# First product of tile q+2 and second product of tile q in one TensorE pass, two matmuls to one, with 128 stationary columns in every second product

### What does this kernel compute?

```python
x = x + 0.5 * ffn(layernorm(x))      # 8 experts, one for each token
x = x + ssm(layernorm(x))            # a linear recurrence over the tokens, 128 complex states
x = x + 0.5 * ffn(layernorm(x))

def ffn(x):                          # D = 256, F = 1024, E = 8
    logits = x @ Wr                  # the largest picks the expert e of the token
    h = gelu(x @ W1[e] + b1[e], approximate=False)
    return max(softmax(logits)) * (h @ W2[e] + b2[e])
```

### Which lines change?

TensorE gets one function, `products(first_of, second_of)`, for the first product of tile q+2 and the second of tile q: for each of the eight blocks f it issues three times two matmuls of the first product and one of the second. The second product always takes all 128 columns of h as stationary, and all 128 rows of its PSUM bank. The transposes of tile q+3 stand in the middle of the pass. The waits are now made by half pass. ScalarE and VectorE take their lists in the order that goes with it, one half of the gelus and of the splits of h at a time; the first result is later, and the split of x for tile q+3 is the last item of VectorE's turn. The helpers behind `COLUMNS` go.

```diff
 ScalarE
                 norm(2)
+                gelu(0, 0)
+                gelu(0, 1)
+                high_x(2)
+                gelu(1, 0)
                 for q in range(NT):
-                    (both halves of the gelus of tile q)
-                    if q + 2 < NT:
-                        high_x(q + 2)
+                    if q + 1 < NT:
+                        gelu(q + 1, 1)
                     if q + 3 < NT:
                         norm(q + 3)
+                        high_x(q + 3)
+                    if q + 2 < NT:
+                        gelu(q + 2, 0)
 VectorE
                 split_x(0)
                 if ph == 1:
                     low_part(5, 1)
-                    low_part(6, 1)
                 split_x(1)
                 if ph == 1:
+                    low_part(6, 1)
                     low_part(7, 1)
-                split_h(0)
+                split_x(2)
+                split_h(0, 0)
+                split_h(0, 1)
                 for q in range(NT):
-                    if q + 2 < NT:
-                        split_x(q + 2)
                     if q + 1 < NT:
-                        split_h(q + 1)
+                        split_h(q + 1, 0)
+                    if q >= 1:
+                        result(q - 1)
+                    if q + 1 < NT:
+                        split_h(q + 1, 1)
                     if q + 3 < NT:
                         expert_of(q + 3)
-                    result(q)
+                        split_x(q + 3)
                     ...
+                result(NT - 1)
 TensorE
+                PARTS = ((0, 0, 0), (0, 0, 1), (0, 1, 0), (0, 1, 1), (1, 0, 0), (1, 1, 0))
+
+                def products(first_of, second_of, meanwhile=None):
+
+                    if first_of is not None:
+                        pe.wait_ge(s["xt"], first_of + 1)
+                        w1, n_cols, x = weight_at[first_of], width(first_of), xts[first_of % 2]
+                    if second_of is not None:
+                        if second_of >= 2:
+                            pe.wait_ge(s["o_chain"], second_of - 1)
+                        if second_of == 0 and ph == 1:
+                            pe.wait_ge(w_lo, NW)
+                        w2, rows, h = weight_at[second_of], slice(0, P), hs[second_of % 2]
+                        out_of = bank[4 + second_of % 2][rows, 0:D]
+                    for half in range(2):
+                        fs = range(4 * half, 4 * half + 4)
+                        w1_of, w2_of = {}, {}
+                        if first_of is not None:
+                            acc = bank[2 * (first_of % 2) + half]
+                            if first_of >= 2:
+                                pe.wait_ge(s["gelu"], first_of * 2 - 3 + half)
+                            ...
+                            for a in w1_of.values():
+                                pe.lower_ap(a, for_matmul_weights=True)
+                        if second_of is not None:
+                            pe.wait_ge(s["hsplit"], second_of * 2 + half + 1)
+                            ...
+                            for a in w2_of.values():
+                                pe.lower_ap(a)
+
+                        def first(f, k):
+                            ...
+                            wpart, d, xpart = PARTS[k]
+                            last = pe.matmul(acc[:, f % 4 * P:f % 4 * P + n_cols], w1_of[f, wpart, d], x[:, xpart, d, 0:n_cols],
+                                             start=(k == 0), stop=(k == 5))
+                            ...
+
+                        def second(f, k):
+                            ...
+                            hpart, wpart = ((0, 0), (0, 1), (1, 0))[k]
+                            last = pe.matmul(out_of, h[:, hpart, f, rows], w2_of[f, wpart], start=(f == 0 and k == 0),
+                                             stop=(f == FC - 1 and k == 2))
+                            ...
+
+                        for f in fs:
+                            for k in range(3):
+                                first(f, 2 * k)
+                                first(f, 2 * k + 1)
+                                second(f, k)
                         if half == 0 and meanwhile is not None:
                             turn_tile(meanwhile)
 
-                product1(0, w, meanwhile=1)
+                products(0, None, meanwhile=1)
+                products(1, None, meanwhile=2)
                 for q in range(NT):
-                    if q + 1 < NT:
-                        w_next = weights_of(q + 1)
                     if q + 2 < NT:
-                        turn_tile(q + 2)
-                    if q + 1 < NT:
-                        product1(q + 1, w_next)
-                    product2(q, w)
-                    w = w_next
+                        weight_at[q + 2] = weights_of(q + 2)
+                    products(q + 2 if q + 2 < NT else None, q, meanwhile=q + 3 if q + 3 < NT else None)
+                    del weight_at[q]
```

More of the change, by code:

```diff
@@ L61 @@
 BETWEEN = (NJ + 2, NT - 1)
-COLUMNS = (NJ + 3, NJ + 3)
 class Chain:
@@ L181, in macaron @@
         xts = [view(10240 + k * 256, 2, DC, P, dt=F16) for k in range(2)]
-        outcols = [view(6912 + k * D, DC, P) for k in range(2)]
         xs = view(0, NJ, RW)
@@ L227, in macaron @@
         a_nb = sem("a_nb")
-        cols_done = sem("cols_done")
-        cols_out = sem("cols_out")
         a_t = sem("a_t")
@@ L272, in width @@
             return P if slot(q) < NJ else STEP * (NT - slot(q))
[L274 to L280, removed]
         def in_slot(k):
@@ L591, in high_x, with gelu @@
                     act.activation(xts[q % 2][:, 0, :, 0:width(q)], src, ACT.Copy, scale=xscale[:, bass.ds(e, 1)]).then_inc(s["xt_hi"], 1)
[L593 to L598, removed]
+                def gelu(q, half):
+                    e = experts[q]
+                    act.wait_ge(s["m1"], q * 2 + half + 1)
+                    if q >= 2:
+                        act.wait_ge(s["hsplit"], q * 2 - 3 + half)
+                    for f in range(half * 4, half * 4 + 4):
+                        src = bank[2 * (q % 2) + half][:, (f % 4) * P:(f % 4) * P + width(q)]
+                        last = act.activation(hb[q % 2][:, f, 0:width(q)], src, ACT.Gelu,
+                                              bias=b1t[:, bass.ds(e * FC + f, 1)], scale=inv1[:, bass.ds(e, 1)])
+                    last.then_inc(s["gelu"], 1)
                 norm(0)
@@ L949, in split_x, with split_h @@
                         .then_inc(s["xt"], 1)
-                def split_h(q):
+                def split_h(q, half):
                     sc = hscale[:, bass.ds(experts[q], 1)]
-                    if by_columns(q - 2):
-                        dve.wait_ge(cols_done, nth_by_columns(ph, q - 2))
-                    elif q >= 2:
+                    if half == 0 and q >= 2:
                         dve.wait_ge(s["m2"], q - 1)
[L958 to L966, removed]
+                    f = slice(4 * half, 4 * half + 4)
+                    dve.wait_ge(s["gelu"], q * 2 + half + 1)
+                    of = slice(0, width(q))
+                    dve.tensor_scalar(hs[q % 2][:, 0, f, of], hb[q % 2][:, f, of], sc, None, ALU.mult) \
+                        .then_inc(s["h_hi"], 1)
+                    dve.wait_ge(s["h_hi"], q * 2 + half + 1)
+                    dve.scalar_tensor_tensor(hs[q % 2][:, 1, f, of], hb[q % 2][:, f, of], sc,
+                                             hs[q % 2][:, 0, f, of], ALU.mult, ALU.subtract).then_inc(s["hsplit"], 1)
                 def result(q):
@@ L993, in ffn @@
                     low_part(5, 1)
-                    low_part(6, 1)
                 split_x(1)
                 if ph == 1:
+                    low_part(6, 1)
                     low_part(7, 1)
-                split_h(0)
+                split_x(2)
+                split_h(0, 0)
+                split_h(0, 1)
                 for q in range(NT):
-                    if q + 2 < NT:
-                        split_x(q + 2)
-                    if by_columns(q - 1):
+                    if q + 1 < NT:
+                        split_h(q + 1, 0)
+                    if q >= 1:
                         result(q - 1)
                     if q + 1 < NT:
-                        split_h(q + 1)
+                        split_h(q + 1, 1)
                     if q + 3 < NT:
                         expert_of(q + 3)
-                    if not by_columns(q):
-                        result(q)
+                        split_x(q + 3)
                     if ph == 1:
@@ L1244, in weights_of @@
                     return pe.snap(pe.value_load(eid[0:1, slot(q):slot(q) + 1], min_val=0, max_val=E - 1) * (2 * WB))
-                def product1(q, w, meanwhile=None):
-                    pe.wait_ge(s["xt"], q + 1)
-                    n_cols = width(q)
-                    for half in range(2):
[L1251 to L1266, removed]
@@ new lines, in ffn @@
```

(71 more changed lines are left out.)

### Where does the old version spend its time?

The page is one execution under the profiler, slowest core; times in us unless marked ns, Lnnn a source line. Parts: engine busy times, 40 slices in busy tenths (PEclk is TensorE's granted clock), DMA queues, the critical chain, the costliest instruction groups (busy, mean ns, idle before and its releaser), DMA issues.

```text
span 616.2 us, 18693 instructions
## 1 busy us (share of the span) xinstructions
PE 558.5 (91%) x6548; PEld 515.4 (84%) x6548; DVE 466.7 (76%) x1001; ACT 410.1 (67%) x966; POOL 287.2 (47%) x326
## 2 busy tenths in 40 slices
PE   6992158999999999999999989699999999999996
PEld 5992047999999999999977768589999999999996
DVE  5778997888887888777849995766776666676664
ACT  3898977676677777676355753277667776766763
POOL 0024075655565554652263141555555555555532
PEclk9999999999999999999999986799999999999999
DMA  7999012211111121121081113111111111212110
GB/s 248 369 372 376 25 26 97 61 46 54 54 49 53 40 46 44 45 54 29 25 267 69 69 69 121 37 37 57 51 53 52 45 54 36 54 46 46 51 30 15
DMA packets 34873, 51.94 MB, mean 84 GB/s; under 512 B 6747, under 2 KB 27933, under 8 KB 34528
## 3 DMA queue, kind: packets, MB, share of 16 engines
q1 hardware_dynamic: 24800, 31.93, 15.2%
q0 software_dynamic: 9984, 18.83, 11.5%
HBM read 37.98 MB, written 14.59 MB: 85 GB/s over the span
## 4 chain that ended last, share of the span: by engine, by line
PE 76%; DVE 10%; issue 5%; DMA 4%; POOL 3%; SPq 1%; ACT 0%; POOLq 0%; ACTq 0%; DVEq 0%
PE banks L1263 30%; PE banks L1285 11%; PE banks L1287 11%; PE banks L1286 11%; PE banks L1196 4%; PE banks L1238 3%; DVE weights_arena L1122 2%; PE banks L1168 2%; DMA weights_arena<-x_after_ffn 2%; POOL weights_arena L424 1%; DMA recf<-records,sorti 1%; DVE weights_arena L1119 1%; DVE weights_arena L1103 1%; PE banks L1395 1%; DVE weights_arena L1131 1%
## 5 line engine op out<-in xcount | busy, mean ns | idle before, releaser
L617 ACT ACTIVATE weights_arena<-banks,b1t,inv 128x128 f32<-128x128 f32 (+7 forms) x624 | 220.1, 459 | 31.3 <-PE banks L1263 31.1
L1263 PE MATMUL banks<-weights_arena 128*128 128x128 f16 (+7 forms) x3744 | 206.9, 214 | 1.1 <-DVE weights_arena L948 1.0
L1263 PEld LDWEIGHTS banks<-weights_arena 128*128 x3744 | 199.9, 98 | 3.2 <-issue 2.1
L1285 PE MATMUL banks<-weights_arena 128*128 (+7 forms) x624 | 170.3, 273 | 0.2 <-issue 0.2
L1286 PE MATMUL banks<-weights_arena 128*128 (+7 forms) x624 | 170.1, 273 | 0.0
L1287 PE MATMUL banks<-weights_arena 128*128 (+7 forms) x624 | 170.1, 273 | 0.0
L962 DVE TENSOR_SCALAR weights_arena<-weights_arena,hscale 128x512 f16<-128x512 f32 (+5 forms) x156 | 74.3, 476 | 76.3 <-ACT weights_arena L617 75.6
L965 DVE SCALAR_TENSOR_TENSOR weights_arena<-weights_arena,hscale 128x512 f16<-128x512 f32 (+5 forms) x156 | 109.8, 704 | 5.6
L591 ACT ACTIVATE weights_arena<-banks,xscale 128x256 f16<-128x256 f32 (+7 forms) x78 | 35.6, 456 | 90.6 <-PE banks L1238 90.6
L424 POOL DMA_INDIRECT recf<-records,sorti x78 | 76.9, 986 | 23.8 <-issue 23.8
L430 POOL DMA_INDIRECT out<-weights_arena,sorti x39 | 39.5, 1013 | 78.0 <-DVE weights_arena L982 71.2
(11 more groups left out here) (216 smaller groups left out, 651.2 us busy)
## 6 DMA issues: line engine op xcount, KB each, us to landing
weights_arena<-L_ffn_W SPq DMA_DIRECT2D x16, 1024.0 KB, 12.6
weights_arena<-x_after_ffn SPq DMA_DIRECT2D x8, 516.0 KB, 8.5
weights_arena<-L_attn_u SPq DMA_DIRECT2D x8, 512.0 KB, 11.0
x_after_ssm<-weights_arena SPq DMA_DIRECT2D x8, 512.0 KB, 2.9
weights_arena<-L_ffn_b SPq DMA_DIRECT2D x2, 1024.0 KB, 5.0
recf<-records,sorti POOLq DMA_INDIRECT x78, 2.5
weights_arena<-L_attn_u,sorti POOLq DMA_INDIRECT x39, 3.3
x_after_ffn<-weights_arena,sorti POOLq DMA_INDIRECT x39, 2.5
```

The costliest lines, as they stand in the source:

```text
L617: last = act.activation(hb[q % 2][:, f, 0:width(q)], src, ACT.Gelu, bias=b1t[:, bass.ds(e * FC + f, 1)], scale=inv1[:, bass.ds(e, 1)])
L1263: last = pe.matmul(acc[:, f * P:f * P + n_cols], weights[wpart * DC + d], xts[q % 2][:, xpart, d, 0:n_cols], start=(n == 0), stop=(n == 5))
L1285: pe.matmul(acc, hs[q % 2][:, 0, f, of], high, start=(f == 0), stop=False)
```

### How long did it take before?

| | |
|---|---|
| median of 3 runs | 614.73 us (614.29 to 617.52) |
| the profiled execution's own time | 617.95 us |
| its span | 616.2 us |
| TensorE matmuls busy | 558.5 us, 91% of the span |
| VectorE busy | 466.7 us, 76% |
| ScalarE busy | 410.1 us, 67% |
| GpSimd busy | 287.2 us, 47% |
| TensorE's share of the chain that ended last | 76% |
| TensorE busy between 100 and 340 us | 236.9 of 240 us |
| TensorE busy between 400 and 600 us | 199.4 of 200 us |
| VectorE busy in the same stretches | 195.2 of 240, 135.3 of 200 us |

### What happened to the run time?

Slower: a run takes 3.4% more time than it did.

The changed kernel is slower: 636.79 us as the median of 10 runs (633.47 to 638.98), against 615.26 us for the kernel before in the same comparison. The ratio is 1.0341 with a 95% interval of 1.0312 to 1.037, so about 21 us are lost; 621 us, within 611 to 630 us, had been predicted.

What follows compares the result with a forecast made beforehand. TensorE's rate was taken to set the time in both feed-forward stages. The sum was 614.7 - 1.5 + 7 + 2.5 = 622.7 us; as several waits may partly hide, 621 us was predicted, range 611 to 630.

Steps and rivals of the forecast that it cites:

- the steady rate: TensorE in both feed-forward stages: no matmul removed, alternating long and short makes neither shorter; no change from 5.52 us a full tile.
- VectorE's loop: VectorE's list per pass, a 5.4 us loop, fits full passes but not narrow ones; loses about 5 us in stage one, 2 us in two.
- ScalarE keeps up: ScalarE in each tile: the eight gelus take 2.90 us, so no loss was counted.
- The start: Each stage's first combined pass waits: 2.7 us of copy and splits against 1.4 us of matmuls; 1.3 us twice, 2.5 us.
- The 128 columns: Second product, always 128 stationary columns: about 0.25 us back in three tiles of each stage, 1.5 us in all.
- The way to the other side: Matmuls' 2.5 ns above their columns vanishes when alternating: 2 ns for 72 matmuls in 78 tiles, 11 us, giving 611 us; faster 0.2.

Runs made afterwards that it cites:

- the kernel with the blocks apart: Changed kernel with only the alternation undone: in each half, 24 first-product matmuls come first, then 12 of the second; 630.11 us, ratio to before 1.0213.

### Why was the prediction wrong?

A slower kernel was forecast and came, but 621 us were forecast with 611 to 630 us as range, and 636.8 us were measured. The main cause of the measured outcome is that TensorE's sequencer computes the 24 register addresses of a half pass in one run, and in the alternating passes this run is not hidden. With constant addresses the changed kernel took 623.6 us (1.011 times the kernel before in the same comparison) and with the same addresses spread over the blocks 622.0 us (1.015 times), against 636.8 us (1.034 times); the kernel before, by contrast, took 613.7 us with constant addresses and 615.1 us with its own. Why it is not hidden, that the run outlasts the matmuls already issued, is argued from the kernel with the blocks apart and was not measured by itself.

That the kernel with constant addresses lands near 621 us does not bear the sum out: its terms missed in both directions, as told below.

- "I put the steady rate at no change." This is the step that failed, though half of it held. The array's rate is unchanged: a triple takes 0.22 us in either order. But I had priced a pass as its matmuls alone and no time for what the sequencer does between them. A full pass rose from 5.52 us to 5.66 us, the gap standing ahead of its first matmul, and each late wait in a narrow pass cost 0.4 to 0.6 us more on top of the wait, since the 24 addresses come after it: after late transposes the next matmul came 0.66 us later, and 0.28 us later with constant addresses; after a late split of x 0.67 us, and 0.06 us with constant addresses. The chain of the kernel before had shown such time, 0.42 us of "issue" between a split of x and the next matmul, and the sum used it as a delay of VectorE's loop; with constant addresses it is 0.05 us, so it was mostly the 16 addresses. The code of both kernels shows what moved: before, the addresses stood in runs of 16 and 8, each ahead of half a product; after, all 24 of a half pass stand together. The term was 0 and measured 13.8 us over both stages, from tile 4 to tile 38.
- VectorE's loop, 7 us predicted over the narrow passes. I had set a loop of 5.4 us, from the end of one pass over VectorE's list to the split of x that the next pass needs, against passes of 4.04 us: 5 us lost in stage one and 2 us in stage two. The wait exists, and its size depends on the address work, since 0.42 us of that loop was mostly addresses. With constant addresses TensorE lost 1.3 us to it in the four narrow passes of stage one and nothing in those of stage two (summed from the starts of the matmuls, above their usual 0.11 us). With 24 addresses and the blocks apart they came to 5.3 us in the same four passes, the address time included. A late split of x in the changed kernel (first block) and at the same tile with constant addresses (second):

```profile
251.00 0.48 DVE L935 SCALAR_TENSOR_TENSOR weights_arena<-banks,xscale,weights_arena 128x256 f16<-128x256 f32 x1
...
252.15 0.28 PE L1273 MATMUL banks<-weights_arena 128*128 128x128 f16 x2 [0.71 <-DVE weights_arena L935]
```

```profile
246.87 0.48 DVE L935 SCALAR_TENSOR_TENSOR weights_arena<-banks,xscale,weights_arena 128x256 f16<-128x256 f32 x1
...
247.41 0.28 PE L1269 MATMUL banks<-weights_arena 128*128 128x128 f16 x2 [0.26 <-DVE weights_arena L935]
```

- That ScalarE keeps up, since its eight gelus take 2.90 us. In narrow passes it did not: the normalised rows of tile q+3 stand behind four gelus, and with constant addresses TensorE waited for them in every narrow pass, 0.9 us in each stage (summed in the same way). The term was 0. The rows come 0.05 us ahead of the transposes:

```profile
584.68 0.61 ACT L562 ACTIVATE weights_arena<-weights_arena,recf 128x256 f32<-128x256 f32 x1
...
585.34 0.44 PE L1224 MATMUL banks<-ident,weights_arena 128*128 128x128 f32 x2 [0.16 <-ACT weights_arena L562]
```

- The start, 2.5 us predicted. Here the mechanism was right: in stage two the first combined pass begins at 417.61 us, 0.28 us after VectorE has split the first half of h, which stands behind the split of x for tile 2. The trace puts 1.57 us of idle TensorE there:

```profile
415.67 0.48 DVE L935 SCALAR_TENSOR_TENSOR weights_arena<-banks,xscale,weights_arena 128x256 f16<-128x256 f32 x1 [3.14 <-ACT weights_arena L578]
416.07 0.48 DVE L946 TENSOR_SCALAR weights_arena<-weights_arena,hscale 128x512 f16<-128x512 f32 x1
416.58 0.75 DVE L949 SCALAR_TENSOR_TENSOR weights_arena<-weights_arena,hscale 128x512 f16<-128x512 f32 x1
```

```profile
417.61 0.28 PE L1273 MATMUL banks<-weights_arena 128*128 128x128 f16 x2 [1.57 <-DVE weights_arena L949]
```

The starts of both stages together grew by 4.5 us to the transposes of tile 4, more than predicted; 2.1 us of it in stage two, and 2.4 us in stage one, where the granted clock was 0.93 against 1.00 before, so that part of it may not be the change's. VectorE had been idle 3.14 us ahead of that split of x, while ScalarE worked on the gelus of tile 0 (412.28 to 415.18 us) and only then on the copy of x for tile 2: the new orders made x wait for all eight gelus and h wait for x.
- The ends of the stages were left out. They grew by 2.6 us. The last half of the last tile's h is split only behind the result of tile 36, and the last two results wait for earlier scatters as before; in stage one GpSimd issued one such scatter only at 308.28 us and the last result ended at 314.76 us. Of the 2.6 us, 1.2 us are gone with constant addresses and some 0.6 us are the work that the moved transposes leave there; that the order is the reason for the rest was read from the trace and not tried.
- The 128 columns, 1.5 us gained. In the kernel before, this alone shortened the two stages by 1.5 us in the trace, as was summed, and the time by nothing that can be told from zero (ratio 0.9991, 0.9967 to 1.0015). The Trainium skill, "TensorE: Matmul & The Clock Gate", section "Weight-path perf modes — Fast Weight Load (FWL) and DoubleRow", says that the fast load needs the full 128 columns; that the slow passes were those with 64 or fewer agrees with it in direction only, since with 80 columns no loss showed.
- The way to the other side, that the 2.5 ns above the columns vanish in an alternation (611 us), did not occur: two short and one long matmul took 0.22 us with constant addresses as well as before. The same page of the Trainium skill, section "Wait — 56ns, not 53.3ns?", calls these 2.5 ns a fixed cost of each matmul downstream of decode; by that rule, alternating could never have won them back, and the trace agrees.

What is left open: how many matmuls TensorE holds in hand, which would say by how much a run of addresses may grow before it shows. An estimate from these runs: 24 addresses take about 0.61 us (0.67 us less 0.06 us), and 0.09 to 0.20 us of it showed in a full pass of stage two, so 0.4 to 0.5 us of matmuls were in hand, six or seven at the mix's 74 ns. As many long ones, at 109 ns, last 0.6 to 0.8 us, which fits that the same addresses cost nothing in full passes of stage two once the blocks stand apart (630.1 us in all). No run varied the number.

### What carries over to other kernels?

Where matmuls take their weights from register addresses, count the address work as instructions of TensorE's sequencer: put it next to the few matmuls that need it, and not in one run behind a wait or at the joint of two passes. Here that gave back 12.5 of the 14.7 us lost between tile 4 and tile 38, though the kernel (622.0 us) stayed slower than the one before (615.1 us). Before alternating two products, compare the two blocks' rate with that of the mix: here 0.221 us against 0.22 us, so there was nothing to win, and the deeper lag cost time at the start and end of each stage, 7.1 us in the trace, a part of it addresses. A reordering is best tested once with all addresses constant: the difference is what the addresses and register reads cost.

### What did the runs show of the hardware?

- From the end of a late split of x to the first matmul went 0.67 to 0.82 us with 24 weight addresses ahead of it, 0.43 us with 16, 0.26 us with 6 and 0.06 to 0.15 us with none. After late transposes the next matmul came 0.66 us later with 24 addresses, and 0.27 to 0.28 us with 6 or none. The rows name this "issue", or count it to the wait before it: nothing that the profile records as a release ends it.
- A run of addresses can be wholly hidden or not, with the same instructions: 5.52 us for a full pass behind 12 long matmuls, 5.66 us behind a mix of long and short.
- Short and long matmuls alternate at exactly the sum of their own intervals: 13 passes took 71.74 us in blocks and 71.74 us alternating.
- A second product with 48 stationary columns makes its pass 0.26 us longer than one with 128 (5.78 us against 5.52 us).
